# v ahead of the scores, wide masks, q's division on GpSimd and x1's norm on ScalarE, in a decoder layer's batch pipeline

### What is the reference?

```python
q, k = _rope(q, k); q = elu(q) + 1; k = elu(k) + 1
# causal: K_sum and KV run over the tokens
num = einsum('bhd,bhde->bhe', q_t, KV)
den = maximum(einsum('bhd,bhd->bh', q_t, K_sum), 1e-6)
x1 = x + (num / den[..., None]) @ Wo.T
x2 = x1 + depool(rmsnorm(ctx, g_init)[..., :256]) + rmsnorm(layernorm(x1), g_res) @ W_in.T + b_in
out = x2 + experts(layernorm(x2))        # top-k tokens of each expert
```

### What does the change do?

The projection of v moves on TensorE ahead of the scores, and ScalarE's copy of v ahead of the copy of the turned x1. The four masks of a slot become two of twice the width, over one PSUM tensor of four banks. The two products with the sine become one that reads the halves in reverse order. q times the inverse denominators moves from VectorE to GpSimd. The norm of x1 moves from VectorE to ScalarE (except in the last slots), for which GpSimd computes a shift as well. The context's scale is applied in ScalarE's copy of the depooling matrix, not in a product on GpSimd.

```diff
-        sm = sb("sm", [T, 2, H, T])
+        sm = sb("sm", [T, 2, 4, 4, T])
-        sc = [pb(f"sc{i}", [128, 512]) for i in range(4)]
+        sc_all = pb("sc_all", [128, 4 * 512])
+        sc = [sc_all[:, i * 512:(i + 1) * 512] for i in range(4)]
...
# GpSimd: norm_power
-                if n != 1 and not (n == 2 and isinstance(b, int) and b == B - 1):
+                if not (isinstance(b, int) and (n == 1 and b >= B - 3 or n == 2 and b == B - 1)):
                     pool.wait_ge(rstd_ready[n], b + 1)
                     pool.sem_inc(pool_passed, 1)
                     pool.tensor_scalar(shifted[:, n, j:j + 1], ...).then_inc(shifted_ready[n], 1)
# GpSimd: slot
                     norm_power(1, k - 1, ...)
...
+                if has(k + 1):
+                    p = (j + 1) % 2
+                    pool.wait_ge(rden_ready, k + 2)
+                    pool.tensor_tensor(qn[:, p].rearrange("t (h d) -> t h d", h=H), phi[:, p, 0:D].rearrange("t (h d) -> t h d", h=H),
+                                       rden[:].rearrange("t (h a) -> t h a", a=1).to_broadcast([T, H, DH]), ALU.mult).then_inc(qn_ready, 1)
                 if has(k + 3):
                     norm_power(0, k + 3, (j + 3) % STEP, EPS_LN)
...
-                    pool.tensor_scalar(hp[0:T, j, :], cx[:, j, 0:D], cxr[:, j:j + 1], None, ALU.mult).then_inc(cxn_ready, 1)
-                    pool.wait_ge(cxn_ready, k + 1)
-                    pool.tensor_tensor(hp[0:T, j, :], hp[0:T, j, :], ginit[:], ALU.mult).then_inc(hp_ready, 1)
+                    pool.tensor_tensor(hp[0:T, j, :], cx[:, j, 0:D], ginit[:], ALU.mult).then_inc(hp_ready, 1)
# ScalarE: slot
-                    act.activation(dep[0:T, (j + 1) % 2, :], tp[1][0:T, 0:T], ACT.Copy).then_inc(dep_ready, 1)
+                    act.wait_ge(cxr_ready, k)
+                    act.activation(dep[0:T, (j + 1) % 2, :], tp[1][0:T, 0:T], ACT.Copy, scale=cxr[...]).then_inc(dep_ready, 1)
...
                 if has(k - 1) and not (isinstance(k, int) and k >= B - 2):
+                    normalise(1, k - 1, (j + 3) % STEP, xn[:, 1, (j + 3) % STEP, :])
+                if has(k + 2):
+                    # the two copies of v, which stood behind x1nT and x2nT
...
+                if has(k - 1) and not (isinstance(k, int) and k >= B - 2):
                     act.wait_ge(t2_full, k)
                     act.activation(x1nT[...], tp[0][:, 0:KD * T], ACT.Copy).then_inc(x1nT_ready, 1)
# TensorE: slot
+                project_v(k, j)
                 scores(k, j)
                 turn_x1(k, j)
                 turn_x2(k, j)
-                project_v(k, j)
# VectorE
-                    dve.tensor_tensor(turned[:, :, 0, :], halves[:, :, 1, :], sin(0), ALU.mult)
-                    dve.tensor_tensor(turned[:, :, 1, :], halves[:, :, 0, :], sin(1), ALU.mult).then_inc(rope_done, 1)
+                    dve.tensor_tensor(turned, halves[:, :, ::-1, :], sin, ALU.mult).then_inc(rope_done, 1)
...
-                    for q in qs:
-                        dve.wait_ge(sc_full, k * 4 + q + 1)
-                        dve.tensor_tensor(masked(j, q), raw(q), mask, ALU.mult).then_inc(sm_ready, 1)
+                    for half in halves:
+                        dve.wait_ge(sc_full, k * 4 + 2 * half + 2)
+                        dve.tensor_tensor(masked(j, half), raw(half), mask, ALU.mult).then_inc(sm_ready, 1)
...
-                divide_q(k, j)
```

More of the change, by code:

```diff
@@ L346, in decoder_layer, with raw, masked @@
         steps = const("steps").rearrange("p (r c) -> p r c", c=CAND)
[L349 to L355, removed]
+        mask = causal.rearrange("s (q h t) -> s q h t", q=1, h=1).to_broadcast([T, 2, 4, T])
+        def raw(half):
+            return sc_all[0:T, half * 1024:(half + 1) * 1024].rearrange("s (q n) -> s q n", q=2)[:, :, 0:4 * T].rearrange("s q (h t) -> s q h t", t=T)
+        def masked(j, half):
+            return sm[:, j % 2, 2 * half:2 * half + 2]
         @block.sync
@@ L454, in slot @@
                     pool.tensor_tensor(cxr[:, j:j + 1], cxms[:, j:j + 1], const("minus_half")[0:T], ALU.pow).then_inc(cxr_ready, 1)
-                    pool.wait_ge(cxr_ready, k + 1)
-                    pool.sem_inc(pool_passed, 1)
-                    pool.tensor_scalar(hp[0:T, j, :], cx[:, j, 0:D], cxr[:, j:j + 1], None, ALU.mult).then_inc(cxn_ready, 1)
-                    pool.wait_ge(cxn_ready, k + 1)
-                    pool.tensor_tensor(hp[0:T, j, :], hp[0:T, j, :], ginit[:], ALU.mult).then_inc(hp_ready, 1)
+                    pool.tensor_tensor(hp[0:T, j, :], cx[:, j, 0:D], ginit[:], ALU.mult).then_inc(hp_ready, 1)
             slots(pool, slot)
@@ L512, in slot @@
                     act.wait_ge(dep_full, k)
-                    act.activation(dep[0:T, (j + 1) % 2, :], tp[1][0:T, 0:T], ACT.Copy).then_inc(dep_ready, 1)
+                    act.wait_ge(cxr_ready, k)
+                    act.activation(dep[0:T, (j + 1) % 2, :], tp[1][0:T, 0:T], ACT.Copy, scale=cxr[:, (j + 3) % STEP:(j + 3) % STEP + 1]).then_inc(dep_ready, 1)
                 if has(k):
@@ L524, in slot @@
                 if has(k - 1) and not (isinstance(k, int) and k >= B - 2):
+                    normalise(1, k - 1, (j + 3) % STEP, xn[:, 1, (j + 3) % STEP, :])
+                if has(k + 2):
+                    if isinstance(k, int) and k == -2:
+                        act.wait_ge(vzero_ready, 1)
+                    act.wait_ge(v_full, k + 3)
+                    for e in range(2):
+                        act.activation(vp[:, (j + 2) % STEP].rearrange("t (a e) f d -> t a e f d", e=2)[:, :, e, e, :],
+                                       mm[1][0:T, 0:D].rearrange("t (a e d) -> t a e d", e=2, d=DH)[:, :, e, :], ACT.Copy).then_inc(v_ready, 1)
+                if has(k - 1) and not (isinstance(k, int) and k >= B - 2):
                     act.wait_ge(t2_full, k)
@@ L532, in slot @@
                     act.activation(x1nT[:, (j + 1) % 2].rearrange("p k t -> p (k t)"), tp[0][:, 0:KD * T], ACT.Copy).then_inc(x1nT_ready, 1)
[L533 to L539, removed]
                 if has(k + 3) and not (isinstance(k, int) and k == SLOT0):
@@ L661, in key_sum @@
                     need(pe, phi_ready, k + 2)
-                    need(pe, sm_ready, k * 4)
+                    need(pe, sm_ready, k * 2)
                     pe.matmul(sc[0][0:T, 0:D], causal, phi[:, (j + 1) % 2, D:2 * D], start=True, stop=True).then_inc(ksum_full, 1)
@@ L678, in output_proj @@
                 need(pe, yT_ready, b + 1)
-                need(pe, sm_ready, (b + 1) * 4)
+                need(pe, sm_ready, (b + 1) * 2)
                 for c in range(KD):
@@ L758, in router @@
                     need(pe, x2nT_ready, k - 1)
-                    need(pe, sm_ready, k * 4 + 2 if has(k) else B * 4)
+                    need(pe, sm_ready, k * 2 + 1 if has(k) else B * 2)
                     for c in range(KD):
@@ L768, in values @@
                     qs = (2 * half, 2 * half + 1)
-                    need(pe, sm_ready, k * 4 + qs[1] + 1)
+                    need(pe, sm_ready, k * 2 + half + 1)
                     for c in range(2):
@@ L774, in values @@
                                 last = pe.matmul(mm[0][32 * q:32 * q + 32, c * T:(c + 1) * T], vp[:, j, h].rearrange("t f d -> t (f d)"),
-                                                 sm[:, j % 2, h, :], start=(e == 0), stop=(e == 1))
+                                                 sm[:, j % 2, q, c * 2 + e, :], start=(e == 0), stop=(e == 1))
                     if half == 1:
@@ L999, in _ @@
             cos = const("cos").rearrange("t (a d) -> t a d", a=1).to_broadcast([T, 2 * H, DH])
-            def sin(i):
-                half = const("sin")[:, i * DH // 2:(i + 1) * DH // 2]
-                return half.rearrange("t (a d) -> t a d", a=1).to_broadcast([T, 2 * H, DH // 2])
+            sin = const("sin").rearrange("t (a i d) -> t a i d", a=1, i=2).to_broadcast([T, 2 * H, 2, DH // 2])
             heads = "t (h d) -> t h d"
@@ L1038, in inverse @@
                     dve.reciprocal(rden[:], den1[:]).then_inc(rden_ready, 1)
[L1040 to L1045, removed]
             def add_x1(b, j):
@@ L1067, in norm_x1 @@
             def norm_x1(k, j):
-                if has(k - 1):
+                if has(k - 1) and isinstance(k, int) and k >= B - 2:
                     normalise(1, k - 1, (j + 3) % STEP, xn[:, 1, (j + 3) % STEP, :])
@@ L1086, in first_places, with mask_scores @@
                 hits_of(k + 1, (j + 1) % STEP)
-            def mask_scores(k, j, qs):
+            def mask_scores(k, j, halves):
                 if has(k):
-                    for q in qs:
-                        dve.wait_ge(sc_full, k * 4 + q + 1)
-                        dve.tensor_tensor(masked(j, q), raw(q), mask, ALU.mult).then_inc(sm_ready, 1)
+                    for half in halves:
+                        dve.wait_ge(sc_full, k * 4 + 2 * half + 2)
```

(9 more changed lines are left out.)

### What does the profiler show before the change?

The page is one execution under the profiler, slowest core; times in us unless marked ns, Lnnn a source line. Parts: engine busy times, 40 slices in busy tenths (PEclk is TensorE's granted clock), DMA queues, the critical chain, the costliest instruction groups (busy, mean ns, idle before and its releaser), DMA issues.

```text
span 347.3 us, 7282 instructions
## 1 busy us (share of the span) xinstructions
PE 281.4 (81%) x2319; PEld 218.8 (63%) x2319; DVE 261.5 (75%) x735; ACT 198.8 (57%) x525; POOL 169.9 (49%) x245
## 2 busy tenths in 40 slices
PE   2667999999999999999987521137999999999992
PEld 2333667666667666676765311113599999999992
DVE  1855889999999999999976338776367887788761
ACT  2232456666666756667544226560297779777960
POOL 4234466766666676666554300001427545745243
PEclk9967999999999999999999655555899999999998
DMA  7999100121111011122010010000146869777422
GB/s 219 277 281 367 41 15 21 36 56 53 54 53 33 21 54 54 54 56 55 18 38 16 14 40 1 1 0 4 52 148 159 271 191 261 195 244 217 94 26 28
DMA packets 23448, 33.18 MB, mean 96 GB/s; under 512 B 2440, under 2 KB 18572, under 8 KB 23308
## 3 DMA queue, kind: packets, MB, share of 16 engines
q1 hardware_dynamic: 20572, 29.08, 27.8%
q0 software_dynamic: 2848, 3.75, 6.3%
HBM read 27.26 MB, written 5.56 MB: 95 GB/s over the span
## 4 chain that ended last, share of the span: by engine, by line
PE 72%; DVE 15%; issue 3%; ACT 3%; DMA 2%; POOL 2%; POOLq 1%; SPq 0%; ACTq 0%; DVEq 0%
PE mm L708 9%; PE mm L774 6%; PE mm L754 5%; PE tp L623 5%; PE mm L899 4%; PE sc L721 4%; PE sc L885 4%; PE sc L887 4%; PE sc L886 4%; PE mm L901 4%; PE mm L900 4%; PE sc L681 4%; PE mm L745 3%; DVE hits L1218 3%; PE mm L783 3%
## 5 line engine op out<-in xcount | busy, mean ns | idle before, releaser
L485 POOL DMA_INDIRECT out<-yo,idx x16 | 33.2, 2076 | 41.1 <-DVE yo L1309 38.9
L471 POOL DMA_INDIRECT xg<-rows,idx x16 | 19.9, 1243 | 47.0 <-DVE idx L1280 38.8
L423 POOL TENSOR_SCALAR spread<-mv 112x1 f32<-112x1 f32 x48 | 14.0, 292 | 50.0 <-DVE mv L993 48.5
L708 PE MATMUL mm<-wqkv,xnT 128*112 128x512 f32 x64 | 34.7, 669 | 2.7 <-ACT xnT L510 2.7
L899 PE MATMUL mm<-w_hi,h_hi 128*112 128x256 f32 x128 | 36.5, 286 | 0.0
L1092 DVE TENSOR_TENSOR sm<-sc,tab 112x448 f32<-112x448 f32 x64 | 35.5, 613 | 0.6 <-PE sc L721 0.5
L900 PE MATMUL mm<-w_lo,h_hi 128*112 128x256 f32 x128 | 35.8, 280 | 0.0
L901 PE MATMUL mm<-w_hi,h_lo 128*112 128x256 f32 x128 | 35.8, 280 | 0.0
L885 PE MATMUL sc<-x_hi,w_hi 128*128 128x224 f32 x128 | 35.1, 274 | 0.5 <-DVE x_lo L1288 0.5
L887 PE MATMUL sc<-x_hi,w_lo 128*128 128x224 f32 x128 | 35.2, 275 | 0.0
L886 PE MATMUL sc<-x_lo,w_hi 128*128 128x224 f32 x128 | 35.1, 274 | 0.0
(11 more groups left out here) (194 smaller groups left out, 801.9 us busy)
## 6 DMA issues: line engine op xcount, KB each, us to landing
w1s<-w SPq DMA_DIRECT2D x8, 1024.0 KB, 7.2
w2s<-w SPq DMA_DIRECT2D x8, 1024.0 KB, 5.4
cx<-ctx_patches SPq DMA_DIRECT2D x16, 224.0 KB, 2.9
rows<-xr SPq DMA_DIRECT2D x16, 115.5 KB, 1.9
out<-xs SPq DMA_DIRECT2D x16, 112.0 KB, 2.5
xs<-x SPq DMA_DIRECT2D x3, 448.0 KB, 8.2
b2r<-b SPq DMA_DIRECT2D x1, 896.0 KB, 12.3
wqkv<-wqkvT SPq DMA_DIRECT2D x1, 768.0 KB, 5.1
```

Of the source, the lines that this page charges most:

```text
L485: pool.indirect_dma_start(out_rows, bass.IndirectOffsetOnAxis(ap=idx[:, h, e:e + 1], axis=0), yo[:, e % EU, h, :], None, compute_op=ALU.ad ...
L708: last = pe.matmul(mm[0][0:T, 0:2 * D], xnT[:, j % 2, c, :], wqkv[:, c, 0:2 * D], start=(c == 0), stop=(c == KD - 1))
```

### How long did it take before?

| | |
|---|---|
| median of 3 runs | 346.33 us (345.75 to 348.43) |
| profiled execution | 349.08 us, span 347.3 us |
| busy: PE, VectorE (DVE) | 281.4 us (81%), 261.5 us (75%) |
| busy: ScalarE (ACT), GpSimd (POOL) | 198.8 us (57%), 169.9 us (49%) |
| chain that ended last | PE 72%, DVE 15% |
| 100 to 140 us: PE, DVE, ACT, POOL busy of 40 us | 37.77, 37.27, 26.06, 27.25 us |

### What did the forecast say?

The prediction took a ring through GpSimd, ScalarE and VectorE, nearly as long as almost-full TensorE's turn, to become the bound: 0.66 us more over about 12 full turns, 8 us, giving 354 us, range 346 to 360.

### What happened to the run time?

The kernel now needs 1.5% more time.

| | before | after |
|---|---|---|
| median | 346.17 us (345.75 to 348.43, 4 runs) | 352.27 us (351.47 to 354.85, 4 runs) |
| ratio | | 1.0153, 95% interval 1.0115 to 1.0191 |
| profiled execution, span | 349.08 us, 347.3 us | 351.47 us, 349.6 us |

The change costs 6.1 us. The execution of the kernel before that was profiled is 2.9 us above the median of its kernel; that of the kernel after is the shortest of its four. So the two spans differ by 2.3 us only.

What follows compares the result with a forecast made beforehand.

Steps and rivals of the forecast that it cites:

- A ring over GpSimd: VectorE's statistics of x1, GpSimd's addition, ScalarE's two maps, VectorE's exponent map, next statistics: 0.66 us more a turn, 8 us over 12.
- The rotation's addition on GpSimd: GpSimd's adding of the rotated halves starts some 0.88 us later: 1.33 us put ahead of it, a third absorbed by idle.
- a shift of 0.27 with a wait of 0.21: On GpSimd, ahead of the rotation's addition: the shift of x1, 0.27 us, with a wait of about 0.21.
- a product of 0.86: On GpSimd: q times the inverse denominators, 0.76 us by the nearest 256-column row, plus about 0.1 between instructions.
- 0.45 idle: GpSimd's idle time just before the rotation's addition, 0.45 us, absorbing a third of the 1.33 us added.
- VectorE's wait of 0.22 for the output projection: On VectorE: its own 0.22 us wait closes, so 0.66 us more a turn is expected.
- The earlier v: On TensorE: removes the 0.56 us a turn wait for v's copy, but TensorE then waits for the exponent map.
- The rival: GpSimd's pieces shorten, ring stays under TensorE's work, 12 to 13 turns each lose 0.5 us: 340 us; over 1% faster 0.15.

### Why was the prediction right on the time and wrong on the place?

The main cause of the 6.1 us (346.17 to 352.27 us, ratio 1.0153) is the place of q times the inverse denominators in GpSimd's in-order list during two filling slots, those of k = -1 and 0, in which the pipeline has no full set of batches yet. It stands ahead of the norm of x and of the rotation's addition, and waits there 6.28 and 9.33 us for denominators that VectorE computes only later. With the product placed behind the addition in these two slots alone the kernel took 347.38 us, a ratio of 0.9982; with it back on VectorE there, 1.0002. The kernel before with nothing but these two products moved took 352.23 us, 1.0163. In the full slots the same product on GpSimd costs about 1% more (with it on VectorE there alone the kernel took 349.16 us, 1.0051), but what the rest of the change saves makes up for that.

Point by point:

- *A ring over GpSimd lengthens every full turn by 0.66 us, 8 us in 12 turns.* This is the step that failed. Ten full slots went from 102.86 to 103.65 us, 10.29 to 10.365 each, 0.08; the first seven did not grow at all, and the last slots returned the rest: from the fifth run of the exponent map on VectorE, which comes once a slot, to the first line of the selection both kernels take 150.1 us. The ring itself is real: with the change VectorE waits 6.2 us in 11 slots (60 to 170 us) for ScalarE's exponentials, and with the product back on VectorE in the full slots that wait is gone and a slot takes 10.13 us. It was its length that was mis-sized. That 354 us came near the measured 352.27 was luck: the time was lost in the filling, for which the prediction had no term.
- *The rotation's addition on GpSimd starts 0.88 us later, by a shift of 0.27 with a wait of 0.21 and a product of 0.86, less 0.45 idle.* It started 0.25 later, counted from the statistics of x1 (105.90 - 102.46 = 3.44 us before, 109.19 - 105.50 = 3.69 after). The shift with its wait was sized rightly, 0.26 and 0.21. The product with its gap took 0.70, not 0.86: the row it was sized by, 757 ns, was another product of 256 columns, and the mean here was 620 ns (0.75 us in the filling). The three steps for the norm of x shrank from 1.65 to 1.36 us, which the prediction left as they were. The idle 0.45 was used up, as foreseen. Together these give 0.43; the other 0.18 lies in the gaps between the pieces.
- *VectorE's wait of 0.22 for the output projection closes.* It shrank, from 1.3 us in six waits (60 to 170 us) to 0.3 in two, and is still 0.18 in the slot read. The way from the exponent map to the next statistics of x1 went from 4.22 us (108.53 to 102.46 + 10.29) to 3.87 (111.83 to 115.70), 0.35 less.
- *The earlier v only lets TensorE wait elsewhere, for the exponent map.* It waits elsewhere, but less, 3.1 us in 10 waits instead of 6.2 in 11, and mostly for the copy of the turned x1; for the exponent map 0.8 us in three. And the early v is needed: put back behind the turns, with the rest of the change kept, the kernel took 361.43 us, ratio 1.0409, as TensorE then waits 0.85 us a slot for x1's norm from ScalarE and 0.56 for the copy of v.
- *The rival: GpSimd's pieces run shorter beside a lighter VectorE, and the kernel reaches 340 us.* One part of it held: GpSimd's three steps for the norm of x did get shorter, by 0.29 us. The ring did not stay under TensorE's work, and the gain was absent, for two reasons: the filling, and the 0.23 us that the product on GpSimd costs in a mean full slot. With it on VectorE everywhere the kernel takes 343.72 us, ratio 0.9847. So the rest of the change is worth 1.5%, and the move of one product costs twice that.
- *What the prediction put at nothing:* the first slots. It read one full slot and multiplied. In the filling VectorE runs the rotation's products ahead of the denominators, in full slots behind them; the same product on GpSimd waits 6 to 9 us in the filling and 0 in full slots.

Where the norm of x got shorter is seen beside VectorE. In a full slot of the kernel before (timeline):

```profile
103.73 0.41 DVE L997 TENSOR_SCALAR xn<-xs,mv,rstd 112x256 f32 x1
103.81 0.37 POOL L423 TENSOR_SCALAR spread<-mv 112x1 f32<-112x1 f32 x1
104.06 0.50 DVE L965 TENSOR_TENSOR hit<-tab,place 125x336 bf16<-125x336 f32 x1
...
104.26 0.72 POOL L425 TENSOR_TENSOR rstd<-spread,tab 112x1 f32<-112x1 f32 x1
```

GpSimd's addition on one column ends with VectorE's norm of x1, at 104.18 and 104.14 us, and takes 0.37 us; after the change that norm is on ScalarE, and the same addition takes 0.22 (at 107.88), the power behind it 0.57 rather than 0.72. The Trainium skill, "SBUF — State Buffer", "Who interferes with whom", says that VectorE and GpSimd share a pair of ports, held by one of them for a whole instruction, when VectorE runs a two-port mode or reads two inputs from SBUF. The trace agrees with it for the power beside `hit`, which reads two tensors: 0.15 us longer, though not by the whole 0.30 us that `hit` still ran. For the addition only the common end speaks for it, as no row shows the mode of the norm. No run here took the contention alone, so that it shortened the norm of x is likely, not shown.

### What carries over to other kernels?

An instruction moved to another engine's in-order list moves all that stands behind it: ask of each kind of slot, filling, full and draining, what the moved one waits for, and who stands behind it. A pipeline's first slots may run the producer in another order than the full ones, so a wait that is 0 in the full slots was 9 us in the filling. Undo a change of several parts one part at a time: here one part cost 3.1% (1.0153 against 0.9847) and hid 1.5% of gain.

### What did the runs show of the hardware?

TensorE's projection of q and k in slot -1 (k = -1, in the filling), before, after, and with the product back on VectorE in the two filling slots:

```profile
16.32 3.42 PE L708 MATMUL mm<-wqkv,xnT 128*112 128x512 f32 x4 [2.70 <-ACT xnT L510]
...
16.27 1.97 PE L713 MATMUL mm<-wqkv,xnT 128*112 128x512 f32 x4 [1.99 <-ACT xnT L512]
...
16.27 1.97 PE L713 MATMUL mm<-wqkv,xnT 128*112 128x512 f32 x4 [2.01 <-ACT xnT L512]
```

It took 3.42 us in the profiled execution of the kernel before and 1.97 in that of the kernel after, at the same place and from nearly the same start. The granted clock was 0.54 from 16.4 to 19.7 us before, mostly the 1.2 GHz level, and 1.00, the 2.4 GHz level, from 16.4 to 18.2 us after; the shorter time is near that of full slots (1.93 us, granted clock 1.00). TensorE had stood idle 2.70 and 1.99 us just ahead of it. In slot 0 the projection took 3.71 us in both, at a granted clock of 0.50, the 1.2 GHz level. So 1.45 us of the difference between the two profiled executions comes from the clock in slot -1 and not from the change; it makes the kernel before look slower there.

On GpSimd one operation on one column, beside a busy VectorE, took far longer than elsewhere: the shift of x in slot 0 of the kernel after took 1.31 us, against a mean of 0.27 from 60 to 170 us, and 1.28 us where only the product was moved in the filling slots of the kernel before. It ended at 36.89 us, with VectorE's scan at 36.90. What held it up no run took apart.
